# Feed-forward stage: gate products of all rows first, up products beside the sigmoids, loops written out

## What was changed

The first stage makes only the gate products, for all rows, with two inner blocks of 256 columns in one PSUM bank; the bank is copied by one ScalarE instruction of 512 columns. The two fp16 halves of the quantised input, one tile now, are stored to a DRAM scratch and loaded again for the up products. Those run while the gates pass through the sigmoid: ScalarE and VectorE take three banks of up products of row r + 1 between the steps of row r. The scale of up is made with that of the gate product, after the sigmoid stage. The product and down stages keep their steps. All hardware loops of this part are written out, and semaphores count from zero with no first value. In the diff s_cp counts copied banks and s_mx their maxima; SCALED gives the count of scale operations after each scale.

```diff
+        hq_dram = nc.dram_tensor("hq_scratch", (B, P, 2 * CT * T), FP16, kind="Internal").ap()
...
-        UNITS = 4
+        def signal(name, per=1):
+            return Signal(ctx.enter_context(nc.semaphore("s_f_" + name)), per)
+        UNITS = 2 * B
+        RING4 = 4
         HB = IT * T // 2
-        BODIES = 2 * B // UNITS
+        ROW_BANKS = IT // 2
+        RING_BANKS = 6
+        STAGE_BANKS = B * ROW_BANKS
...
-        hq2 = [sb("hq_" + n, [P, 2, CT * T], FP16) for n in ("upper", "lower")]
+        hq2 = sb("hq_halves", [P, 2, 2, CT * T], FP16)
...
+        def nth_bank(w, r, k):
+            return w * STAGE_BANKS + r * ROW_BANKS + k
+        def bank(n):
+            return ps[:, n % RING_BANKS, :]
...
+            def load_h(r):
+                s_hq.wait_ge(sp, r, -1)
+                sp.dma_start(hin[:, r % 2, :], h_dram[bass.ds(r, 1)].rearrange("o p c -> p (o c)"))\
+                    .then_inc(s_h[r % 2].sem, 16)
+            def store_halves(r):
+                s_hl.wait_ge(sp, r, 1)
+                sp.dma_start(hq_dram[bass.ds(r, 1)].rearrange("o p c -> p (o c)"),
+                             hq2[:, r % 2, :, :].rearrange("p n c -> p (n c)")).then_inc(s_hst[r % 2].sem, 16)
+            def load_halves(r):
+                s_hst[r % 2].wait_ge(sp, B // 2, 0)
+                s_ps.wait_ge(sp, 0, nth_bank(0, B - 1, 0) if r == 0 else nth_bank(1, r - 1, 0))
+                sp.dma_start(hq2[:, r % 2, :, :].rearrange("p n c -> p (n c)"),
+                             hq_dram[bass.ds(r, 1)].rearrange("o p c -> p (o c)")).then_inc(s_h2[r % 2].sem, 16)
+            def store_u(r):
+                s_cp.wait_ge(sp, 0, nth_bank(1, r + 1, 0))
+                sp.dma_start(u_dram[bass.ds(r, 1)].rearrange("o p c -> p (o c)"), ubuf[:, r % 2, :])\
+                    .then_inc(s_ust[r % 2].sem, 16)
+            def load_u(r):
+                s_uq.wait_ge(sp, 2 * (r - 1), 0)
+                sp.dma_start(ubuf[:, r % 2, :], u_dram[bass.ds(r, 1)].rearrange("o p c -> p (o c)"))\
+                    .then_inc(s_u[r % 2].sem, 16)
+            def load_x(r):
+                s_y.wait_ge(sp, 2 * (r - 1), 0)
+                sp.dma_start(xres[:, r % 2, :], x2_dram[bass.ds(r, 1)].rearrange("o p c -> p (o c)"))\
+                    .then_inc(s_xr[r % 2].sem, 16)
+            def store_y(r):
+                s_y.wait_ge(sp, 2 * (r + 1), 0)
+                sp.dma_start(io["out"][bass.ds(r, 1)].rearrange("o (i p) c -> p (o i) c", p=P),
+                             yout[:, r % 2, :].rearrange("p (i c) -> p i c", i=TT)).then_inc(s_yst[r % 2].sem, 16)
+            load_h(0)
+            load_h(1)
+            for r in range(B):
+                store_halves(r)
+                if r + 2 < B:
+                    load_h(r + 2)
+            load_halves(0)
+            load_halves(1)
+            for r in range(B):
+                store_u(r)
+                if r + 2 < B:
+                    load_halves(r + 2)
             for k in range(2):
-                s_ust[k].wait_all(sp, B // 2)
-            with sp.Fori(0, B // 2) as bb:
-                for k in range(2):
-                    s_uq.wait_ge(sp, bb, 2 * k - 2)
-                    sp.dma_start(ubuf[:, k, :], u_dram[bass.ds(bb * 2 + k, 1)].rearrange("o p c -> p (o c)"))\
-                        .then_inc(s_u[k].sem, 16)
-            def load_x(bb, j):
-                s_y.wait_ge(sp, bb, 2 * (j + 1 - 2), 1)
-                sp.dma_start(xres[:, j % 2, :], x2_dram[bass.ds(bb * 2 + j, 1)].rearrange("o p c -> p (o c)"))\
-                    .then_inc(s_xr[j % 2].sem, 16)
-            def store_y(bb, j):
-                s_y.wait_ge(sp, bb, 2 * (j + 1), 1)
-                sp.dma_start(io["out"][bass.ds(bb * 2 + j, 1)].rearrange("o (i p) c -> p (o i) c", p=P),
-                             yout[:, j % 2, :].rearrange("p (i c) -> p i c", i=TT))\
-                    .then_inc(s_yst[j % 2].sem, 16)
-            by_blocks(sp, [(0, load_x), (1, store_y)])
+                s_ust[k].wait_ge(sp, B // 2, 0)
+            for r in range(B):
+                load_u(r)
+            load_x(0)
+            for r in range(B):
+                if r + 1 < B:
+                    load_x(r + 1)
+                store_y(r)
             for k in range(2):
-                s_yst[k].wait_all(sp, B // 2)
+                s_yst[k].wait_ge(sp, B // 2, 0)
...
             total(0, INP, 1, hmax[:, :])
-            total(1, GATE, 2, top[:, GATE:UP + 1])
-            for n in range(2 * B):
-                quantise_sigmoids(n // UNITS, n % UNITS)
-            total(2, PROD, 1, top[:, PROD:PROD + 1])
-            s_sc.wait_ge(pool, 0, 8)
-            for n in range(2 * B):
-                quantise_ups(n // UNITS, n % UNITS)
-            total(3, OUTQ, 1, top[:, OUTQ:OUTQ + 1])
+            total(1, GATE, 1, top[:, GATE:GATE + 1])
+            for j in range(UNITS):
+                quantise_sigmoid(j)
+            total(3, UP, 2, top[:, UP:PROD + 1])
+            pool.wait_ge(s_sc.sem, SCALED[UP])
+            for j in range(UNITS):
+                quantise_up(j)
+            total(4, OUTQ, 1, top[:, OUTQ:OUTQ + 1])
         @block.tensor
         def _(pe):
-            prime(pe, s_gu_ps, s_y_ps)
...
-            def gate_and_up(bb, j):
-                s_hl.wait_ge(pe, bb, j + 1, 1)
+            def gate_or_up(w, r):
+                for k in range(ROW_BANKS):
+                    n = nth_bank(w, r, k)
+                    s_mx.wait_ge(pe, n, 1 - RING_BANKS)
+                    for e in range(2):
+                        for c in range(CT):
+                            m = product(bank(n)[:, e * T:(e + 1) * T], [t[:, (2 * k + e) * CT + c, :] for t in wT[w]],
+                                        [hq2[:, r % 2, half, c * T:(c + 1) * T] for half in range(2)],
+                                        start=(c == 0), stop=(c == CT - 1))
+                    m.then_inc(s_ps.sem, 1)
+            for r in range(B):
+                s_hl.wait_ge(pe, r, 1)
+                gate_or_up(0, r)
+            for r in range(B):
+                s_h2[r % 2].wait_ge(pe, r // 2 + 1, 0)
+                gate_or_up(1, r)
...
-            def copy_gu(bb, j):
-                b_, k = lag_pass(bb, j)
-                s_ust[k].wait_ge(act, b_, 0)
-                for it in range(IT):
-                    n = j * IT + it
-                    s_gu_ps.wait_ge(act, bb, n + 1, 1)
-                    act.activation(at_block(bb * 2 + j)[:, it * T:(it + 1) * T], ps[:, n % 6, 0:T], ACT.Copy,
-                                   scale=1.0 / WSCALE)
-                    act.activation(ubuf[:, k, it * T:(it + 1) * T], ps[:, n % 6, T:2 * T], ACT.Copy,
-                                   scale=1.0 / WSCALE).then_inc(s_gu.sem, 1)
...
+            def copy_gate(r, k):
+                n = nth_bank(0, r, k)
+                s_ps.wait_ge(act, n, 1)
+                act.activation(G[:, r, 2 * k * T:2 * (k + 1) * T], bank(n), ACT.Copy, scale=1.0 / WSCALE)\
+                    .then_inc(s_cp.sem, 1)
+            def copy_up(r, k):
+                n = nth_bank(1, r, k)
+                if k == 0:
+                    s_ust[r % 2].wait_ge(act, r // 2, 0)
+                s_ps.wait_ge(act, n, 1)
+                act.activation(ubuf[:, r % 2, 2 * k * T:2 * (k + 1) * T], bank(n), ACT.Copy, scale=1.0 / WSCALE)\
+                    .then_inc(s_cp.sem, 1)
...
+            quantise_h(0)
+            for r in range(B):
+                if r + 1 < B:
+                    quantise_h(r + 1)
+                for k in range(ROW_BANKS):
+                    copy_gate(r, k)
+            act.wait_ge(s_zero.sem, 1)
             act.activation(spare[:, :], spare[:, :], ACT.Sigmoid)
-            s_sc.wait_ge(act, 0, 8)
-            def quantise_gates(bb, j):
-                s_gp.wait_ge(act, bb, j + 1 - UNITS, 1)
-                quantised(act, q16[:, j % UNITS, :], at_half(bb, j), GATE, s_gq)
-            def sigmoid(bb, j):
-                s_gq.wait_ge(act, bb, j + 1, 1)
-                s_sq.wait_ge(act, bb, j + 1 - UNITS, 1)
-                act.activation(sg[:, j % UNITS, :], q16[:, j % UNITS, :], ACT.Sigmoid,
-                               scale=sc[:, GATE:GATE + 1]).then_inc(s_sig.sem, 1)
-            staggered(act, [(0, quantise_gates), (1, sigmoid)])
-            s_sc.wait_ge(act, 0, 13)
-            def quantise_products(bb, j):
-                s_op.wait_ge(act, bb, j + 1 - UNITS, 1)
-                quantised(act, q16[:, j % UNITS, :], at_half(bb, j), PROD, s_pq)
-            staggered(act, [(0, quantise_products)])
-            s_sc.wait_ge(act, 0, 18)
-            def quantise_outputs(bb, j):
-                s_ol.wait_ge(act, bb, j + 1 - UNITS, 1)
-                quantised(act, by_it(q16[:, j % UNITS, :]), at_tokens(bb, j), OUTQ, s_oq)
-            staggered(act, [(0, quantise_outputs)])
+            for k in range(ROW_BANKS):
+                copy_up(0, k)
+            act.wait_ge(s_sc.sem, SCALED[GATE])
+            quantise_gate(0)
```

(267 more changed lines are left out.)

74 lines of the change are left out of this document (13 added, 61 removed).

## The computation

```python
x = x + attention(layernorm(x)); x = x + cross_attention(layernorm(x), ctx)
x = x + ffn(layernorm(x))          # x: 16 rows of 256 tokens x 256 channels

def act_qdq(x):                    # one scale for the whole tensor
    qmax = 2.0 ** (ACT_BITS - 1) - 1.0
    scale = jnp.maximum(jnp.max(jnp.abs(x)) / qmax, 1e-12)
    return jnp.clip(jnp.round(x / scale), -qmax - 1.0, qmax) * scale

def ffn(x, w_gate, w_up, w_down):  # inner width 768
    x = act_qdq(x)
    up = act_qdq(x @ lpbq_dequant(w_up).T)
    gate = act_qdq(x @ lpbq_dequant(w_gate).T)
    sig = fixed_qdq_u16(jax.nn.sigmoid(gate))
    gate = act_qdq(gate * sig)
    o = act_qdq(gate * up)
    return o @ lpbq_dequant(w_down).T
```

## The kernel as it stood

| | before |
|---|---|
| time, median of 3 | 1944.7 us (1940.42 to 1945.72) |
| profiled execution | 1941.41 us |
| its span | 1939.6 us |
| mean granted TensorE clock | 0.907 |
| busy: PE, DVE, ACT, POOL | 1603.9, 1397.0, 1302.0, 947.8 us |
| first product of the feed-forward part | 1600.23 us from the start |
| first sigmoid product on VectorE | 1739.04 us |
| last maximum of the sigmoid stage begins | 1797.14 us |
| first quantised output on ScalarE | 1869.73 us |

### One profiled run, no edit

One profiled execution on the slowest core, in us unless ns is written; L12 is line 12 of the kernel. 1 busy time (PEld: TensorE's weight loads), 2 busy tenths in 40 slices (PEclk: granted clock), 3 DMA queues, 4 the chain that ended last, 5 costly groups with the idle time before them and its releaser, 6 DMA issues. The chain is left out here.

```text
span 1939.6 us, 50082 instructions
## 1 busy us (share of the span) xinstructions
PE 1603.9 (83%) x18478; PEld 1303.8 (67%) x18478; DVE 1397.0 (72%) x3320; ACT 1302.0 (67%) x3234; POOL 947.8 (49%) x711
## 2 busy tenths in 40 slices
PE   3899999999999999999999998468788739960039
PEld 2678778778778778778778776357667628850038
DVE  4777777777777777777777775367777745659876
ACT  3677877877877877877877876256666625569443
POOL 0466666666666666656666665245555410014530
PEclk7999999999999999999999998669888869985569
DMA  4598899988989988988998989445565533330434
GB/s 171 118 192 183 180 188 184 185 181 187 180 189 183 185 185 182 187 185 182 181 188 183 186 176 192 139 79 121 123 136 105 124 86 114 130 125 0 148 125 128
DMA packets 636633, 301.41 MB, mean 155 GB/s; under 512 B 579968, under 2 KB 593280, under 8 KB 636032
## 3 DMA queue, kind: packets, MB, share of 16 engines
q1 hardware_dynamic: 636416, 298.51, 69.7%
HBM read 46.49 MB, written 29.36 MB: 39 GB/s over the span
## 5 line engine op out<-in xcount | busy, mean ns | idle before, releaser
L876 POOL TENSOR_TENSOR PH<-Pr,PH 128x896 f16<-128x896 f32 x256 | 483.2, 1888 | 117.1 <-ACT PH L711 117.1
L809 ACT ACTIVATE Pr<-ps,nmax 128x256 f32<-128x256 f32 (+2 forms) x1536 | 451.8, 403 | 117.0 <-DVE nmax L1066 116.5
L641 PE MATMUL ps<-QK 96*128 96x128 f32 (+2 forms) x2048 | 500.5, 372 | 3.5 <-ACT Pr L809 2.3
L856 POOL TENSOR_TENSOR st<-rot 128x512 f32<-128x512 f32 (+1 forms) x208 | 211.6, 1018 | 371.0 <-DVE rot L986 371.0
L641 PEld LDWEIGHTS ps<-QK 96*128 96x128 f32 x2048 | 292.1, 193 | 84.1 <-issue 72.0
L711 ACT ACTIVATE PH<-Pr 128x896 f16<-128x896 f32 x256 | 243.3, 950 | 26.4 <-DMA PT<-PH 11.2
L1061 DVE TENSOR_REDUCE nmax<-ps 128x2 f32<-128x512 f32 x256 | 175.2, 684 | 66.8 <-PE ps L641 66.4
L641 PE MATMUL ps<-maskb,identb 128*128 128x128 bf16 x1024 | 184.8, 221 | 0.0
L672 PE MATMUL ps<-V_upper,PT 128*128 128x33 f16 x2048 | 168.7, 178 | 15.8 <-DMA PT<-PH 15.6
L672 PEld LDWEIGHTS ps<-V_upper,PT 128*128 128x128 f16 x2048 | 162.2, 97 | 24.1 <-issue 19.3
L2084 PE MATMUL ps<-wdT_upper,oq_upper 128*128 128x256 f16 x192 | 53.0, 276 | 143.2 <-DVE oq_lower L2278 143.2
(11 more groups left out here) (299 smaller groups left out, 4759.1 us busy)
## 6 DMA issues: line engine op xcount, KB each, us to landing
QK<-st SPq DMA_DIRECT2D x768, 104.0 KB, 2.2
u_scratch<-ubuf SPq DMA_DIRECT2D x16, 768.0 KB, 3.5
ubuf<-u_scratch SPq DMA_DIRECT2D x16, 768.0 KB, 4.3
PT<-PH SPq DMA_TRANSPOSE x288, 4.1
xin<-in_x SPq DMA_DIRECT2D x16, 256.0 KB, 3.2
x_residual<-in_x SPq DMA_DIRECT2D x16, 256.0 KB, 3.4
x_scratch<-x_residual SPq DMA_DIRECT2D x16, 256.0 KB, 2.8
x<-x_scratch SPq DMA_DIRECT2D x16, 256.0 KB, 3.2
```

Of the source, the lines that this page charges most:

```text
L641: return pe.matmul(out, left, right, start=start, stop=stop, skip_group_check=True)
L809: m = act.activation(Pr[:, h % 2, to:to + width], S[:, 64 + at:64 + at + width], ACT.Exp, bias=nmax[:, h % 2, c:c + 1])
L856: pool.tensor_tensor(out, rot1[:, k % 2, :, 0:width], rot2[:, k % 2, :, 0:width], ALU.add)\
L876: pool.tensor_tensor(both[:, 1, :], Pr[:, h % 2, :], both[:, 0, :], ALU.subtract)\
```

## Timing with the edit

Run time went down by 1.6%.

| | before | after |
|---|---|---|
| median | 1945.21 us (4 runs) | 1913.35 us (4 runs) |
| ratio after / before | | 0.9836, 95% interval 0.9816 to 0.9855 |
| profiled execution, its span | 1941.41, 1939.6 us | 1913.71, 1911.9 us |
| mean granted TensorE clock | 0.907 | 0.923 |

A forecast was written before the change was run, and what follows sets the result against it. The prediction took TensorE to bound the first stage and VectorE the sigmoid stage, narrowly ahead of ScalarE. It summed 62 - 31 - 1 = 30 us less, giving 1915 us, range 1899 to 1933 us.

The forecast's parts named there:

- step on the pace: Sigmoid stage with up products: VectorE sets the pace, narrowly, at 5.6 us a row; stores and loads of halves stay beside.
- The gain of the first stage: First stage, bound by TensorE: 36 of 72 products per row remain, so 62 us of 124 us go.
- The cost under the sigmoids: Sigmoid stage: 45 maxima of up banks on VectorE at 0.69 us each add 31 us.
- The way in which it could have ended slower: Sigmoid stage: TensorE granted only 1.2 GHz, 7.7 us a row, gives back 33 us, ending at 1948 us; slower 0.03.
- The terms around it: Outside the two main stages: four more scale operations add about 1 us; product and down stages keep their length.

## Afterwards

### Why the prediction was right, and where its step on the pace failed

**The main cause.** The kernel went from 1945.21 to 1913.35 us (ratio 0.9836, 0.9816 to 0.9855) because 36 of the 72 products of each row left a stage in which TensorE was the limit and went under the sigmoids, where TensorE stood still. The stage of the products shrank from 129.15 to 66.53 us; the sigmoid stage that took them in, called the joint stage here, grew from 59.08 to 88.46. With the loops written out and the old order of work kept, the kernel took 1943.38 us, ratio 0.9985 (0.9969 to 1.0001), and its product stage stayed at 129.06 us: the order of the work made the gain, not the form of the loops.

**The gain of the first stage** was forecast as 62 us, from 0.108 us a product with TensorE busy throughout. It was 62.6. The Trainium skill, page "TensorE: Matmul & The Clock Gate", section "Wait — 56ns, not 53.3ns?", gives the step from one product to the next at full clock as columns / 2.4 GHz plus about 2.5 ns, an estimate of 109 ns for 256 columns. The trace agrees: in the kernel after, 86 products in a row begin between 1667.78 and 1677.06 us, 109 ns apart.

**The cost under the sigmoids** was forecast as 31 us, and the stage grew by 29.4. The size was right; the reason given was not. The prediction had VectorE set the pace at 5.6 us a row and said that the stores and loads of the quantised halves stay beside the work. This is the step that failed: the late halves, which it put at nothing, set the pace. Two errors met in it:

- VectorE needs less than was forecast. 0.89 us for its instructions on half a row was an average over a stretch, and 0.69 us for a maximum was the duration of one. What counts is the distance from start to start. (In the kernel before, the gate products on VectorE also lasted longer, 1.06 us on average against 0.96 after; that makes the stage of before 3 us longer, and why was not tried.) The timeline of VectorE with the load of the halves moved ahead of the store, where VectorE had no gap:

```profile
1698.22 0.95 DVE L2264 TENSOR_REDUCE ab<-G 128x1 f32<-128x768 f32 x1
1699.08 0.68 DVE L2239 TENSOR_REDUCE am<-ps 128x1 f32<-128x512 f32 x1
1699.68 0.95 DVE L2258 TENSOR_TENSOR G<-q,s 128x768 f32<-128x768 int16 x1
1700.54 0.95 DVE L2264 TENSOR_REDUCE ab<-G 128x1 f32<-128x768 f32 x1
```

  A maximum of a bank (0.68 us long) is followed after 0.60 us, an instruction on half a row (0.95 us long) after 0.86. A row is 4 x 0.86 + 3 x 0.60 = 5.24 us, and fifteen rows with up maxima and one without give 82 us; that kernel's joint stage took 83.15.

- The halves of row r + 2 come late, and this, with the slow stretches of TensorE told of below, costs the rest. SyncE issues their load behind the store of the ups of row r, which waits for ScalarE's last copy of that row. One round in the timelines of the kernel after (SyncE's queue, TensorE, then ScalarE):

```profile
1696.98 0.32 SPq L2008 DMA_DIRECT2D u_scratch<-ubuf  x1
1697.40 0.38 SPq L2003 DMA_DIRECT2D hq_halves<-hq_scratch  x1
```

```profile
1701.51 0.28 PE L2090 MATMUL ps<-hq_halves,wuT_upper 128*128 128x256 f16 x1 [0.76 <-DMA hq_halves<-hq_scratch]
```

```profile
1707.36 0.59 ACT L2151 ACTIVATE ubuf<-ps 128x512 f32<-128x512 f32 x1
```

  Store issued at 1696.98, load at 1697.40, first product 4.1 us later, last copy of row r + 2 begun at 1707.36, its store issued at 1707.97: 10.99 us for two rows, 5.5 a row, where VectorE's own work is 5.24. The rounds up to 1708 us took 10.9 to 11.0 us; those from 1703 to 1744, where the two stretches of slow products told of below lie and two loads took over 5 us, took 11.6 to 12.4. From 1681.26 to 1755.08 us the stores stood 5.68 us apart on average.

That this chain, and not VectorE, set the pace is shown by three runs. With the load issued ahead of the store the joint stage fell from 88.46 to 83.15 us, TensorE's 20.3 us of waiting for the halves was gone, its slow stretches too, and the kernel took 1908.02 us. ScalarE finished rows 4.75 us apart at first, and from 1717 us on 5.25 apart, VectorE's pace. With most of VectorE's added work taken away instead (maxima over 64 of 512 columns, so that the scale of up is not the reference's) the stage fell by 1.9 us only and the kernel took 1915.29 us, no less than with that work. With both it took 1904.00 us and the stage 75.54 us.

On the load itself the Trainium skill, page "DMA: Bandwidth & Descriptors", section "Anatomy of one DMA — SWDGE (gpsimd) path", gives about 2.0 us plus bytes / 436 GB/s for transfers issued by GpSimd; an estimate from that page for 256 KB is 2.6 us. These are issued by SyncE, and the trace differs with what lies ahead of them: 2.5 to 2.7 us for loads issued 3.1 us behind a store of 768 KB, 4.0 us for most issued 0.4 us behind one, in whichever order the program has the two.

**ScalarE** was put at 5.2 to 5.8 us a row, with 0.87 us for each instruction on half a row (38.45 us of 45 instructions is 0.85) and up to 0.76 us for a copy. With the chain and VectorE both relieved it was busy for 60.00 of 60 us, and its rows followed each other after 4.74 us:

```profile
1701.93 0.99 ACT L2162 ACTIVATE sg<-q,sc 128x768 f32<-128x768 int16 x1
1702.76 1.14 ACT L2151 ACTIVATE ubuf<-ps 128x512 f32<-128x512 f32 x2
1703.71 1.01 ACT L2129 ACTIVATE q<-G,inv 128x768 int16<-128x768 f32 x1
1704.54 1.01 ACT L2162 ACTIVATE sg<-q,sc 128x768 f32<-128x768 int16 x1
...
1706.67 1.01 ACT L2162 ACTIVATE sg<-q,sc 128x768 f32<-128x768 int16 x1
```

Again the starts count: an instruction of 1.0 us on 768 columns is followed after 0.83 us, and two copies take 0.95. ScalarE was thus half a microsecond a row below VectorE's 5.24, not next to it. The Trainium skill, page "ScalarE: Activation LUTs", states that successive ACTIVATEs overlap by about 93 ns (section "What ACT_TABLE_LOAD costs"); in the kernel after, instructions of 0.93 us start 0.83 us apart, which agrees, while the 1.01 us long ones here overlap by 0.18.

**The way in which it could have ended slower**, TensorE granted only 1.2 GHz in the broken work of the joint stage, came true in two short stretches and not in the rest. Each began 0.8 to 1.0 us after TensorE had waited for the halves and gone on, and lasted 3.4 us. The second, and the busy time and clock (0.50, the share of 2.4 GHz) of one microsecond in it:

```profile
1731.27 0.28 PE L2090 MATMUL ps<-hq_halves,wuT_upper 128*128 128x256 f16 x1 [2.90 <-DMA hq_halves<-hq_scratch]
...
1733.08 0.42 PE L2091 MATMUL ps<-hq_halves,wuT_upper 128*128 128x256 f16 x1
1733.29 0.42 PE L2092 MATMUL ps<-hq_halves,wuT_lower 128*128 128x256 f16 x1
```

```profile
1733.00:1734.00 1.00, 1.00 (x7) 0.67 (x6) 1.00 (x2) 0.83 (x2) 0.00 (x0) 0.50 1.05 311
```

The products of both stretches took 3.3 us more than at 0.109 us each. With the maxima narrowed and the load still late there were two such stretches again; with the load moved ahead there was none while TensorE had work, with wide maxima or narrow. Other waits as long, 3.0 us until 1685.7 and 3.1 until 1720.3, were followed by no fall, so what brings it on is not shown. How much of the 5.3 us that the earlier load saved is the clock's is not parted either. An estimate from the rows above: at 5.5 us a row and 3.4 for the last the stage would take 86 us, so the longer rounds are worth some 2.5 us of the 88.46.

**The terms around it.** Four more scale operations were forecast to add 1 us. The barrier behind the sigmoid stage grew by 2.9 us, and not through them. GpSimd in the kernel after, and then before:

```profile
1762.11 1.65 POOL L2066 TENSOR_SCALAR s<-sg 128x768 uint16<-128x768 f32 x2 [1.30 <-ACT sg L2162]
1772.54 0.37 POOL L2060 PARTITION_ALL_REDUCE tot<-top  x1 [8.78 <-issue]
1779.79 5.03 POOL L2073 TENSOR_SCALAR u<-ubuf,inv 128x768 int16<-128x768 f32 x4 [6.88 <-issue]
```

```profile
1799.47 0.38 POOL L2052 PARTITION_ALL_REDUCE tot<-top  x1 [5.88 <-issue]
1806.91 5.03 POOL L2065 TENSOR_SCALAR u<-ubuf,inv 128x768 int16<-128x768 f32 x4 [7.07 <-issue]
```

GpSimd pauses before the reduction over the partitions, for 8.78 us now and 5.88 before, and again for about 7 us behind it. The scales are made in that second pause, so the four operations cost nothing. The longer first pause costs: the reduction began 4.5 us after VectorE had the maxima, 1.3 before. With the load moved ahead it began 0.6 us after them. Why the pause is longer was not tried; it is not the loops, since it was 5.80 us with those written out alone, and the last reduction of the kernel after had 5.78 ahead of it. The product stage, forecast as unchanged, lost 1.5 us; with the loops written out alone it lost 2.1.

So the total was met within 2 us partly by luck, as errors cancelled: in the joint stage VectorE's work was put 0.4 us a row too high, while the late load, left out of the sum, added about 0.35 us a row (5.3 us over fifteen), the slow stretches of TensorE included.

### What to carry to other kernels

Moving work under a stage in which its engine idles pays by what it takes off the old stage, less what its evacuation (copies, maxima) adds to the engines that bind the new one; price those by start-to-start distances of the timeline, not by the mean duration of one. When data make a trip through DRAM to come back later, write down the round from "buffer free" to "data back" to "buffer free" again and compare it with the pace of the stage: a load queued behind a store that waits for something else inherits that wait. An engine busy for 94% of a stage (VectorE here, 83.03 of 88.46 us) need not set its pace; taking work from it and watching whether the stage shortens tells.

### What the runs showed of the hardware

- The unchanged attention parts ahead did not take the same time in each kernel: the first feed-forward product came at 1600.23, 1605.76, 1603.61, 1605.87, 1606.55 and 1608.40 us in the profiled executions of the kernel before, of that with only the loops written out, of the kernel after, and of it with the load moved ahead, with narrow maxima, and with both. Fifteen executions of the kernel before spread from 1939.86 to 1950.71 us. Differences of a few microseconds are read from stages within one part, not from spans.
- Where a reduction over the partitions followed elementwise instructions of GpSimd, the engine paused for 5.8 to 8.9 us ahead of it, and where such instructions followed the reduction, for about 7 us behind it, though the reduction itself is shown as 0.37 us.
- Two limits that overlap hide each other: with a chain at 5.5 us a row and an engine at 5.24, removing the engine's work gave 1.9 us and removing the chain 5.3, together 12.9.
- A load of 256 KB from DRAM landed after 2.5 to 2.7 us when it was issued 3.1 us behind a store of 768 KB, and mostly after 4.0 when it was issued 0.4 us behind one.
- With up to 3.1 us of waiting between rows of products, TensorE kept the full clock for most rows and fell to 1.2 GHz twice, for 3.4 us each; the mean granted clock of 0.93 over the stage does not show how much of the loss lies under work and how much under idle time; the distances between products do.
